# Two layers of gated attention and feed-forward: the first tile's scores and the last rows' variance moved in program order

### What is the reference?

```python
def _L1_xattn_ref(q, k, v, ...):          # 16 heads, 77 keys
    scores = einsum('bhqd,bhkd->bhqk', qh, kh) * scale
    attn = softmax(scores)
    return concat(einsum('bhqk,bhkd->bhqd', attn, vh)) @ Wo + bo

def _L1_ffn_ref(x, wg, w1, b1, w2, b2):   # 8 experts, top 2, capacity 512
    scores = softmax(xt @ wg)
    gvals, gidx = top_k(scores, 2)
    loc = cumsum(one_hot(gidx)) - 1 + offset     # place of a token at its expert
    ...                                          # dispatch, gelu(x @ w1 + b1) @ w2 + b2, combine

x = x + tanh(g_xattn[0]) * L0_xattn(layernorm(x), ctx, ctx)
x = x + tanh(g_ffn[0])   * L0_ffn(layernorm(x))      # dense, piecewise-linear GELU, fixed point
x = x + tanh(g_xattn[1]) * L1_xattn(layernorm(x), ctx, ctx)
x = x + tanh(g_ffn[1])   * L1_ffn(layernorm(x))
```

### What was edited?

In TensorE's loop `scores(0)` goes from g = 18 to g = 17, so from ahead of `project(14)` to ahead of `project(13)`. On VectorE `shift(0)`, which takes the maxima of the scores in two halves and subtracts them, is cut in two: the first half goes ahead of `low_half(15)`, the second stays behind it. In the routing part the aggregation and the variance of the last two tiles go from behind the scan's reduction to ahead of the scan, and `shifts(r4, 1)` from behind the list of expert places to right behind the reduction.

```diff
--- before.py
+++ after.py
@@ -1182,13 +1182,13 @@
                                          in1=xr[:, 4 * c:4 * c + 4, :], op0=ALU.mult,
                                          op1=ALU.add).then_inc(x2_ready, 1)
 
-            def shift(t):
+            def shift(t, halves=(0, 1)):
 
                 if t >= 2:
                     dve.wait_ge(c_trA, 2 * (t - 1))
                     dve.wait_ge(c_trB, t - 1)
                 dve.wait_ge(c_scores, t + 1)
-                for m in range(KD):
+                for m in halves:
                     mx = nmaxC[:, t % 2, HH * m:HH * m + HH]
                     dve.tensor_reduce(mx.rearrange("p (b h) -> p b h", h=2), scored(m), AX_X, ALU.max, negate=True
                                       ).then_inc(c_max, 1)
@@ -1207,6 +1207,8 @@
                         attended(NC - 1)
                 if 1 <= g <= NB_PAIRS:
                     interpolate(g - 1)
+                if g == NB_PAIRS + 1:
+                    shift(0, (0,))
                 if 2 <= g <= NB_PAIRS + 1:
                     low_half(g - 2)
                 if g == 0:
@@ -1218,7 +1220,7 @@
                     if g == 1:
                         stats(NC + 3)
                 if g == NB_PAIRS + 2:
-                    shift(0)
+                    shift(0, (1,))
                 if g == 2 * PAIRS:
                     stats(2 * NC)
                 if g == 2 * PAIRS + 2:
@@ -1332,7 +1334,11 @@
             top_two(4).then_inc(rt_rank, 1)
             heads_residual(NT - 1)
             dve.wait_ge(x3_ready, NT)
-            last_rows = mark(dve.bn_stats(st[:, r4 % 2, 1, :], xr[:, first + 1, :]))
+            link(dve.bn_stats(st[:, r4 % 2, 1, :], xr[:, first + 1, :]))
+            for i in range(n):
+                ins = dve.bn_aggr(mv[:, r4 % NS, i, :], st[:, r4 % 2, i, :])
+            link(ins)
+            dve.tensor_scalar(ve[:, r4 % NS, 0:n], mv[:, r4 % NS, 0:n, 1], LN_EPS, None, ALU.add).then_inc(var_ready, 1)
 
 
             dve.wait_ge(rt_rank, 2)
@@ -1341,11 +1347,7 @@
                                         ALU.mult, ALU.add))
             link(dve.tensor_tensor(maskf, posall, mask_bf[:, :, :, :], ALU.mult))
             posk_at = mark(dve.tensor_reduce(posk, maskf.rearrange("p e k t -> p (k t) e"), AX_X, ALU.add))
-            dve.wait_ge(dve_chain, last_rows)
-            for i in range(n):
-                ins = dve.bn_aggr(mv[:, r4 % NS, i, :], st[:, r4 % 2, i, :])
-            link(ins)
-            dve.tensor_scalar(ve[:, r4 % NS, 0:n], mv[:, r4 % NS, 0:n, 1], LN_EPS, None, ALU.add).then_inc(var_ready, 1)
+            shifts(r4, 1)
             dve.wait_ge(dve_chain, posk_at)
 
 
@@ -1357,8 +1359,6 @@
                                           op1=ALU.add))
             link(dve.scalar_tensor_tensor(out=al_b, in0=al.bitcast(I32), scalar=1.0, in1=expert_base, op0=ALU.mult,
                                           op1=ALU.add))
-
-            shifts(r4, 1)
 
             def paired(choices, n):
 
@@ -1787,7 +1787,7 @@
                     pe.wait_ge(late_split, 1)
                     for m in range(KD):
                         queries_of(0, m)
-                if g == NB_PAIRS + 2:
+                if g == NB_PAIRS + 1:
                     pe.wait_ge(keys_placed, 4)
                     pe.wait_ge(grid_ready, NB_PAIRS)
                     scores(0)
```

### What did one profiled run look like?

How to read it: one execution, slowest core, us unless ns; L and a number is a source line. 1 busy time by engine, 2 the same in 40 slices (tenths; PEclk the granted TensorE clock), 3 DMA queues, 4 the chain that set the end, 5 groups by cost and what they waited for, 6 DMA issues and landing times.

```text
span 487.7 us, 8582 instructions
## 1 busy us (share of the span) xinstructions
PE 452.7 (93%) x3226; PEld 396.6 (81%) x3226; DVE 368.8 (76%) x742; ACT 258.7 (53%) x417; POOL 155.6 (32%) x126
## 2 busy tenths in 40 slices
PE   6999999899998899999998599999999999999991
PEld 4777689798897787888887279989999999999991
DVE  4699998898988978899898955685757575757441
ACT  2668898797865574656564133453434444442220
POOL 3364100010202411424213173224363544545153
PEclk9999999999999999999999799999999999999997
DMA  7413100000000101312215431244363736461041
GB/s 236 146 59 68 60 1 2 0 1 1 1 0 1 36 10 45 112 62 87 72 61 158 143 89 44 23 137 131 98 163 99 186 88 189 97 164 20 4 48 16
DMA packets 37135, 36.06 MB, mean 74 GB/s; under 512 B 6442, under 2 KB 35942, under 8 KB 36966
## 3 DMA queue, kind: packets, MB, share of 16 engines
q1 hardware_dynamic: 30633, 27.65, 17.7%
q0 software_dynamic: 6144, 7.66, 9.3%
q10 hardware_dynamic: 317, 0.21, 0.2%
HBM read 27.69 MB, written 8.39 MB: 74 GB/s over the span
## 4 chain that ended last, share of the span: by engine, by line
PE 68%; DVE 19%; issue 8%; ACT 2%; DMA 1%; POOL 1%; ACTq 0%; DVEq 0%; POOLq 0%
PE PS L1500 16%; PE PS L1502 16%; PE PS L1501 16%; PE PS L1914 6%; PE PS L1860 3%; DVE tmp L1153 2%; PE PS L1520 2%; PE PS L1925 2%; DVE tmp L1165 2%; DVE hT_lo L1173 2%; DVE nmaxC L1193 2%; DVE xn L1031 2%; PE PS L1771 1%; DMA tmp<-in_L_xattn_Wk 1%; DVE tmp L1196 1%
## 5 line engine op out<-in xcount | busy, mean ns | idle before, releaser
L1500 PE MATMUL PS<-w_hi,hT_hi 128*128 128x256 f32 x384 | 110.0, 286 | 0.9 <-DVE hT_lo L1173 0.6
L1502 PE MATMUL PS<-w_hi,hT_lo 128*128 128x256 f32 x384 | 108.6, 283 | 0.0
L1501 PE MATMUL PS<-w_lo,hT_hi 128*128 128x256 f32 x384 | 108.6, 283 | 0.0
L975 ACT ACTIVATE tmp<-PS,biasT 128x512 f32<-128x512 f32 (+1 forms) x80 | 43.7, 600 | 112.2 <-PE PS L1502 112.2
L683 POOL DMA_INDIRECT out<-tmp,dst_idx x32 | 55.8, 1743 | 99.7 <-DVE tmp L1456 93.0
L1500 PE MATMUL PS<-xT_hi,w_hi 128*128 128x512 f32 (+1 forms) x224 | 81.6, 364 | 1.1 <-DVE xT_lo L1039 1.1
L1501 PE MATMUL PS<-xT_lo,w_hi 128*128 128x512 f32 (+1 forms) x224 | 80.8, 361 | 0.0
L1502 PE MATMUL PS<-xT_hi,w_lo 128*128 128x512 f32 (+1 forms) x224 | 80.4, 359 | 0.0
L1500 PEld LDWEIGHTS PS<-w_hi,hT_hi 128*128 128x128 f32 x384 | 73.5, 191 | 3.1 <-DVE hT_lo L1173 1.4
L1501 PEld LDWEIGHTS PS<-w_lo,hT_hi 128*128 128x128 f32 x384 | 73.6, 192 | 1.0
L1502 PEld LDWEIGHTS PS<-w_hi,hT_lo 128*128 128x128 f32 x384 | 73.5, 191 | 0.0
(11 more groups left out here) (257 smaller groups left out, 827.2 us busy)
## 6 DMA issues: line engine op xcount, KB each, us to landing
w_raw<-in_L_ffn_w SPq DMA_DIRECT2D x72, 256.0 KB
residual<-in_x SPq DMA_DIRECT2D x4, 512.0 KB, 5.4
out<-residual SPq DMA_DIRECT2D x3, 512.0 KB, 4.4
normed_rows<-xn SPq DMA_DIRECT2D x3, 512.0 KB, 3.3
kv<-in_L_ffn_b SPq DMA_DIRECT2D x1, 1024.0 KB, 6.9
tmp<-in_L_xattn_Wq SPq DMA_DIRECT2D x2, 256.0 KB, 5.6
out<-residual SPq DMA_DIRECT2D x2, 256.0 KB, 4.5
normed_rows<-xn SPq DMA_DIRECT2D x2, 256.0 KB, 3.5
```

The source lines that it names most:

```text
L975: act.activation(gD[:, G % 2, f, 0:P * n], H[:, G % 2, f, 0:P * n], ACT.Gelu, bias=biasT[:, col:col + 1]).then_inc(e_gelu, 1)
L1500: pe.matmul(o, lh, rh, start=start, stop=False, skip_group_check=skip)
L1501: pe.matmul(o, lh, rl, start=False, stop=False, skip_group_check=skip)
L1502: return pe.matmul(o, ll, rh, start=False, stop=stop, skip_group_check=skip)
```

### What were the times without the change?

| | |
|---|---|
| median of 3 runs | 488.97 us |
| the profiled execution's own time | 489.46 us |
| its span in the profile | 487.7 us |
| granted TensorE clock, mean | 0.987 |
| TensorE matmuls busy | 452.7 us (93%) |
| VectorE busy | 368.8 us (76%) |
| ScalarE busy | 258.7 us (53%) |
| GpSimd busy | 155.6 us (32%) |

### What happened to the run time?

Change in run time: +0.60%.

| | |
|---|---|
| kernel after, median of 5 runs | 491.57 us (491.14 to 492.23) |
| kernel before, median of 5 runs beside it | 488.79 us (488.62 to 489.85) |
| ratio | 1.0060, 95% interval 1.0049 to 1.0071: slower by 0.6% |
| the profiled execution after, its span | 491.14 us, 489.4 us |

The change costs 2.8 us, where 1.45 us was forecast, and the time lies just above the range. In the page of the kernel after, the busy shares in slices of 12.2 us show two slices in which the granted clock (PEclk) is lower than before. The thirteenth, 147 to 159 us, was full and is at 8 tenths. The twenty-fourth, 281 to 294 us, goes from 9 to 8 tenths: the clock is low behind the routing part in both kernels, and that stretch reaches further into the slice now.

What follows compares the result with a forecast made beforehand. TensorE's wait for the query copies was to delay the output copy, on which the tile loop's second turn waits. 488.97 + 1.3 (wait) + 0.15 (routing) gave about 490.4 us, range 489.2 to 491.3 us.

Steps and rivals of the forecast that it cites:

- The scores wait for the query copies, the output copy comes later, and all behind it is 1.3 us later.: Second attention's tile loop: TensorE stands still about 3.5 us, output copy starts at about 157.7, not 156.33: +1.3 us.
- The granted clock was full in this stretch, and I count nothing for it.: TensorE around the moved scores: the granted clock was full there, so nothing was counted for it.
- The sooner shift isn't what ends last, so it wins nothing.: VectorE, second attention: shifted scores end about 1.2 us sooner, but are not what ends last; no gain counted.
- the case against its own forecast: Tile loop: VectorE set the pace, later output copy absorbed but for a few tenths; about 489.1 us, same: chance 0.25.
- The variance ahead of the scan costs 0.15 us.: Routing part: +0.45 us ahead of the scan, -0.2 after the reduction, about -0.1 at the last shift: +0.15 us.

### Why was the prediction wrong: the cost of the lower clock left out, and the wrong engine taken for the pace?

The table compares one trace of each version. Three starts are counted, in us, from the start of VectorE's second last step on the hidden values of the dense feed-forward (the low half of pair 14, L1173, at 147.88 us before), which no version moves: ScalarE's copy of the last projection output (L858), VectorE's maximum over tile 1's scores (L1193), and TensorE's first matmul of the routing part. The last column is the measured ratio to the kernel before.

| | output copy | maximum of tile 1 | first routing matmul | time / before |
|---|---|---|---|---|
| before | 8.45 | 10.00 | 122.04 | 1 |
| after | 11.39 | 12.59 | 124.61 | 1.0060 |
| VectorE's moves alone | 8.26 | 9.47 | 121.57 | 0.9987 |
| TensorE's move alone | 12.73 | 13.94 | 125.98 | 1.0061 |
| after, the standstill filled with 15 unread matmuls | 9.65 | 10.86 | 122.93 | 1.0017 |
| after, queries copied sooner | 8.26 | 9.46 | 121.52 | 0.9991 |
| before, first half of the shift moved alone | 8.26 | 9.46 | 121.52 | 1.0001 |

The main cause of the slowdown: the first tile's scores, put one pair sooner in TensorE's program, need queries that ScalarE copies only later, and TensorE can't pass them by. It stands still for 3.7 us with three projections behind it, and its clock falls to the lower level. With the scores put back the kernel took 487.78 us, and with the order kept and the copies made sooner 488.03 us, against 488.41 us of the kernel before beside both (the kernel after: 491.57 against 488.79 us). With the order and the wait kept and only the standstill filled with matmuls it took 489.24 us: about 2.1 us of the loss went with the filling, nearly all of it the price of the lower clock, and the 0.8 us left are the wait.

Point by point:

- *The scores wait for the query copies, the output copy comes later, and all behind it is 1.3 us later.* The wait is right. The scores started at 148.17 us after 3.72 us of standstill. With the standstill filled by matmuls nobody reads, so that the wait was left and the clock stayed full, the output copy came 9.65 - 8.45 = 1.20 us later. But behind it only 0.86 us were left at tile 1's maximum and 122.93 - 122.04 = 0.89 us at the routing, and that kernel took 489.24 us against 488.41 of the kernel before, 0.8 us more. So this term was too large by 0.4 to 0.5 us; the next point but one says why. (Against the version that has VectorE's moves but not TensorE's, 487.78 us, the wait costs 1.46 us.) The loss is smaller than the standstill, largely because in the old order TensorE had three short waits in this stretch, one for the copies and two for low halves, and has none behind the scores now. That matmuls keep program order is also what the Trainium skill says ("PSUM — Partial Sum Buffer", Engine vs sequencer instructions), and the traces agree: the projection's low half had been ready since about 144.5 us, and it started at 149.51.
- *"The granted clock was full in this stretch, and I count nothing for it."* This is the step that failed. The clock was full in a stretch in which TensorE was kept busy, and the same sum had just put 3.5 us of standstill into it. In the kernel after, the granted clock is 0.50 (1.2 GHz) from about 148.1 to 151.6 us, the scores take 1.41 us instead of 0.81, and matmuls of a projection start every 0.21 us instead of 0.12. Filling the standstill took the ratio from 1.0060 to 1.0017, about 2.1 us; between the two traces it is 124.61 - 122.93 = 1.7 us, and the trace of the kernel after is the fastest of its five runs. Of the 1.7 us, the slower scores are 0.6 us and the slower projection 0.9 us; the other 0.2 us is that the scores start sooner behind the copy in the filled version. Rows of the kernel before could have warned. In the routing part TensorE does nothing for 5.5 us from 270.4 us on, and its clock is 0.50 in the next window and until about 281 us:

```profile
275.95 0.29 PE L1948 MATMUL PS<-tmp 128*128 128x64 bf16 x2 [5.53 <-ACT tmp L963]
```

```profile
270.40:276.00 5.60, 0.07 (x3) 0.83 0.18 62
276.00:280.00 4.00, 4.00 (x37) 0.50 0.91 282
```

  The Trainium skill puts it this way ("TensorE: Matmul & The Clock Gate", Part 1): "the default state is throttled, and activity releases the throttle". It also says that the number of slow matmuls at a kernel's start varies from run to run. The runs show the like behind a standstill in mid-kernel: it was followed by about 3.5 us of the lower clock in one execution and about 6.4 us in another, in which the scores alone had been moved.
- *The sooner shift isn't what ends last, so it wins nothing.* Right for the kernel after, but the reason was not seen. Before, VectorE took up tile 1's scores at 157.88 us, 0.9 us after they were done, straight from the statistics that stand behind tile 0's shift: VectorE set the pace there, and the output copy did not. So in the old order of TensorE the sooner shift wins 0.5 us in the trace, until the wait for tile 1's scores ends it, and VectorE's two moves alone gave 0.9987 (interval 0.9978 to 0.9997). With the scores moved, TensorE is the late one instead, and nothing is won: VectorE then stands for 3.73 us in front of tile 1's maximum,

```profile
160.58 0.80 DVE L1193 TENSOR_REDUCE nmaxC<-PS 128x8 f32<-128x616 f32 x1 [3.73 <-PE PS L1771]
```

  and the scores' move alone cost as much (1.0061) as all moves together (1.0060). For the same reason the wait cost less than forecast. In the filled version TensorE had tile 1's scores done 1.70 us later than before and VectorE took them up 0.86 us later; the other 0.84 us was the time by which VectorE had been late. The prediction named VectorE as pacing the loop only in the case against its own forecast. The premise of that case was true, but it took nearly all of the wait to be absorbed, and about half was.
- *The variance ahead of the scan costs 0.15 us.* Right in sign, and half as large: from the first routing matmul to VectorE's one-hot comparison at L1374 it is 3.72 us before, 3.72 us in the two versions that keep the old order, and 3.78 or 3.79 us in the four that have the new one: 0.07 us. The times can't show so little.

The sum of the traces, then: 0.89 for the wait, 1.68 for what filling the standstill gives back, nearly all of it the clock, and 0.07 for the variance, is 2.64 us. The traces of before and after lie just as far apart at the start of the experts, and the medians differ by 2.8 us. The forecast held 1.3, nothing and 0.15. Its two errors are of opposite sign, so that it missed by less than the clock alone costs.

One more thing is to be known on the sizes. The profiled execution before lost 0.9 us in the experts' part, where TensorE waited for a selection of gates on VectorE (L1421) at 298.4 us, and no other trace has that wait. So the two spans differ by 1.7 us only (487.7 and 489.4), while the first projection of the experts starts 2.75 us later (288.93 against 286.18), 0.1 us of it from upstream of the change.

### What carries over to other kernels?

Before work is moved ahead on an engine that keeps program order, look up when its last operand is there, not only what stood in front of it: whatever is passed over now waits too. If the sum puts a standstill of some microseconds on TensorE, price the lower clock behind it as well, from a place in the same trace where TensorE had stood still; a full clock there in the kernel before doesn't mean that it stays full. And where an engine takes up its input later than it was made, with no idle time in front, that engine sets the pace there: work moved out of its queue into an idle spot can be a gain (0.5 us here), and a small delay of the engine that feeds it is free (0.8 us here).

### What did the runs show of the hardware?

The lower clock after a standstill of 3.7 us lasted 3.5 us in one trace and 6.4 us in another, and the runs of these two versions spread over 1.1 us (491.14 to 492.23) and 1.4 us (490.81 to 492.21). Fifteen matmuls without a reader, 3.41 us of them in place of the standstill, kept the clock full in the traced execution.

The clock can also fall without a standstill. In the first attention of one execution it was down for most of 30 to 34 us (0.57 and 0.58 in its two windows), though TensorE had been busy for 3.40 of 4 us from 24 to 28 us and 1.71 of 2 us from 28 to 30 us, and no gap in front of an instruction there was over 0.4 us; the kernel before was busy for 3.75 and 1.79 us in the same windows and kept it full. Nor does the busy time tell them apart: the version with the filled standstill was busy for 3.41 and 1.60 us there, with the same short gaps, and kept it full too. The cause is open.
